# Second attention pass of the first layer rewritten as a three-iteration pipeline, with its norms applied on ScalarE, and fewer memsets in the first scatter

## The diff under test

B0 leaves the loop form and is written out over 13 iterations plus two of lead-in. In body j VectorE scales q of iteration j+2 and takes the statistics of msg of j+1 and of the output of j; TensorE does the products of j with the transposes and the msg product of j+1 between them. The two norms are applied by ScalarE, as y * x + offset, where VectorE used to apply them; VectorE makes the offset, -mean * y. The product with the sums of K goes through QT where it went through TM; the transposes use the PSUM banks 6 and 7, which were free here. Two small copies of the second sort come earlier. The constant PACED goes from 660 to 620.

```diff
-PACED = 660
+PACED = 620
...
+B0_PE = (named(0, *by_slot("mT", "h0")) + named(1, *by_slot("qT")) + named(0, *by_slot("h1"))
+         + named(1, *by_slot("msg")) + named(0, *by_slot("out")))
+B0_ACT = (named(0, *by_slot("mT", "h0")) + named(1, *by_slot("qT")) + named(0, *by_slot("h1"))
+          + named(1, *by_slot("m")) + named(0, *by_slot("oz")))
+B0_DVE = (named(2, *by_slot("prod", "den", "deneps", "denrec", "q"))
+          + named(1, *by_slot("stats", "mean"), *RSQRT, "offset")
+          + named(0, *by_slot("ox", "or", "ostats", "omean"), *["o" + x for x in RSQRT], "ooffset", *by_slot("og", "r")))
...
# ScalarE
+                for s in slots_of(j + 1):
+                    wait(act, b0_dve.done("offset", j + 1))
+                    hold(act)
+                    for t in range(2):
+                        ins = move(TM[s][:, t, :], ptok(PB[s])[:, t, :], ACT.Identity,
+                                   bias=OFFSET[:, s, t:t + 1], scale=RY[:, s, t:t + 1])
+                    ins.then_inc(*b0_act.add(f"m.{s}", j + 1))
...
# VectorE
-                for s in slots:
-                    normed(s, TM[s], ptok(PB[s]), 0)
-                    normed(s, TM[s], ptok(PB[s]), 1).then_inc(*dve_done.add("B0", "m", slots, s))
...
+                nc.vector.scalar_tensor_tensor(OFFSET[:, 0:n, :], MV[:, 0:n, :, 0], -1.0, y, ALU.mult, ALU.mult)\
+                    .then_inc(*b0_dve.add(pre + "offset", j))
...
# TensorE
-            def body_b0(i, slots):
-                for s in slots:
-                    wait(pe, dve_done.done("B0", "q", i, s))
-                    if not first(i):
-                        wait(pe, act_done.done("B0", "h1", i - 1, s))
-                    turn_tok(pfeat(PC[s]), QT[s]).then_inc(*pe_done.add("B0", "qT", slots, s))
...
+            def body_b0(j):
+                for s in slots_of(j):
+                    wait(pe, b0_act.done(f"m.{s}", j))
+                    wait(pe, b0_act.done(f"qT.{s}", j))
+                    turn_tok(pfeat(PSUMS[s]), TM[s]).then_inc(*b0_pe.add(f"mT.{s}", j))
+                for s in slots_of(j):
+                    wait(pe, b0_act.done(f"mT.{s}", j))
+                    wait(pe, f_loaded.done("B0", j, s))
+                    hidden(pfeat(PB[s]), w0_mix1, 0, ((FT[s], 0), (QF[s], 2))).then_inc(*b0_pe.add(f"h0.{s}", j))
+                for s in slots_of(j + 1):
+                    wait(pe, b0_dve.done(f"q.{s}", j + 1))
+                    turn_tok(pfeat(PSUMS[s]), QT[s]).then_inc(*b0_pe.add(f"qT.{s}", j + 1))
...
+            for j in range(-1, NP):
+                body_b0(j)
```

More of the change, by code:

```diff
@@ L71 @@
                dve=ahead(*LN, "z") + ["kmin", "qmin", "k", "q", "ctx"]),
-    "B0": dict(pe=["qT", "msg", "mT", "h0", "h1", "out"], act=["qT", "mT", "h0", "h1"],
-               dve=LN + ["m"] + ahead("prod", "den", "deneps", "denrec", "q") + ["ox", "or"]
-               + ["o" + x for x in LN] + ["oz", "og", "r"]),
+    "B0": dict(pe=[], act=[], dve=[]),
     "A1": dict(pe=[], act=[], dve=[]),
@@ L125, with by_slot @@
 YRING = 3
+def by_slot(*names):
+    return [f"{x}.{s}" for x in names for s in range(2)]
+B0_PE = (named(0, *by_slot("mT", "h0")) + named(1, *by_slot("qT")) + named(0, *by_slot("h1"))
[5 more added lines that the diff above has]
+          + named(0, *by_slot("ox", "or", "ostats", "omean"), *["o" + x for x in RSQRT], "ooffset", *by_slot("og", "r")))
 A1_PE = (named(0, "k.0", "k.1") + named(-1, "qT.0", "qT.1") + named(0, "q.0", "q.1", "kT.0", "kT.1")
@@ L475, in build @@
               .rearrange("p (t n) -> p t n", t=2) for s in range(2)]
+        QG = [rows[:, 2 * s:2 * s + 2, 0:CH] for s in range(2)]
+        OFFSET = sb("OFFSET", [T, 2, 2])
         spare, taken = srec[:, :, :].rearrange("p t c -> p (t c)"), [0]
@@ L558, in build @@
         ALL_TRANSFERS = [x2_read, x_loaded, z_loaded, q_loaded, f_loaded, q_stored, z_stored, f_stored, k_stored]
+        b0_pe, b0_act, b0_dve = (Steps(sem(f"b0_{n}"), names, NP)
+                                 for n, names in (("pe", B0_PE), ("act", B0_ACT), ("dve", B0_DVE)))
         c0_pe, c0_act, c0_dve = (Steps(sem(f"c0_{n}"), names)
@@ L663, in enter_c0 @@
         def enter_c0(engine):
-            for stages in (pe_done, act_done, dve_done):
-                wait(engine, stages.all("A1.0"))
+            for steps_done in (b0_pe, b0_act, b0_dve):
+                wait(engine, steps_done.end())
             for t in ALL_TRANSFERS:
@@ L686, in build @@
         GROUPED = (DECODED[0] + 8, DECODED[1] + 9)
-        BASED = tuple(x + 2 for x in GROUPED)
+        BASED = (GROUPED[0] + 2, GROUPED[1] + 4)
         WINDOW_STEPS = 10
         PLACE = 2 * NT + 6
-        BLOCKS = (10, 8)
+        BLOCKS = (10, 6)
         FIRST_COLUMNS = WINDOW * WINDOWS
@@ L785, in _, with load_q @@
             load("C0a", (w0_gnn1, byk(a["L0_gnn_W1"])), (w0_gnn2, byk(a["L0_gnn_W2"])))
-            def load_q(i, slots):
-                for s in slots:
-                    if not first(i):
-                        wait(sp, dve_done.done("B0", "q", i - 1, s))
-                    sp.dma_start(QR[s], tiles(q0_d)[:, bass.ds(4 * i + 2 * s, 2), :])\
-                        .then_inc(q_loaded.sems[s], 16)
-            def load_zx(i, slots):
-                for s in slots:
-                    if not first(i):
-                        wait(sp, dve_done.done("B0", "ox", i - 1, s))
-                    sp.dma_start(ZT[s], tiles(xn0_d)[:, bass.ds(4 * i + 2 * s, 2), :])\
+            def load_q(j):
+                for s in slots_of(j):
+                    if j:
+                        wait(sp, b0_dve.done(f"q.{s}", j - 1))
+                    sp.dma_start(QR[s], tiles(q0_d)[:, 4 * j + 2 * s:4 * j + 2 * s + 2, :])\
+                        .then_inc(q_loaded.sems[s], 16)
@@ L799, in load_zx, with load_f @@
+            def load_zx(j):
+                for s in slots_of(j):
+                    if j:
+                        wait(sp, b0_dve.done(f"ox.{s}", j - 1))
+                    sp.dma_start(ZT[s], tiles(xn0_d)[:, 4 * j + 2 * s:4 * j + 2 * s + 2, :])\
                         .then_inc(z_loaded.sems[s], 16)
-                    sp.dma_start(XC[s], tiles(a["x"])[:, bass.ds(4 * i + 2 * s, 2), :])\
+                    sp.dma_start(XC[s], tiles(a["x"])[:, 4 * j + 2 * s:4 * j + 2 * s + 2, :])\
                         .then_inc(x_loaded.sems[s], 16)
[L803 to L807, removed]
+            def load_f(j):
+                for s in slots_of(j):
+                    if j:
+                        wait(sp, b0_pe.done(f"h1.{s}", j - 1))
+                    sp.dma_start(FT[s], xT_d[2 * j + s:2 * j + s + 1, :, :].rearrange("u p (k n) -> p (u k) n", k=2))\
@@ L808, in load_f, with store_r @@
                         .then_inc(f_loaded.sems[s], 16)
[L810 to L813, removed]
+            def store_r(j):
+                for s in slots_of(j):
+                    wait(sp, b0_dve.done(f"r.{s}", j))
+                    sp.dma_start(tiles(r_d)[:, 4 * j + 2 * s:4 * j + 2 * s + 2, :], KT[s])\
                         .then_inc(k_stored.sems[s], 16)
@@ L816, in _ @@
             sp.wait_ge(blanked, 32)
[L817 to L837, removed]
+            load_q(0)
+            load_f(0)
+            load_zx(0)
+            load_q(1)
+            for j in range(-1, NP):
+                load_q(j + 3)
+                if j >= 0:
+                    load_f(j + 1)
+                    load_zx(j + 1)
+                    store_r(j)
@@ L1064, in _ @@
                 wait(pool, mark)
-            wait(pool, pe_done.all("A1.0"))
-            wait(pool, dve_done.all("A1.0"))
+            for steps_done in (b0_pe, b0_act, b0_dve):
+                wait(pool, steps_done.end())
             made(nc.gpsimd.memset(select, MASKED))
@@ L1169, in _ @@
             enter(act, "B0")
-            def body_b0(i, slots):
[L1172 to L1176, removed]
+            def body_b0(j):
+                for s in slots_of(j):
+                    wait(act, b0_pe.done(f"mT.{s}", j))
                     for k in range(2):
-                        ins = move(QF[s][:, k, :], pfeat(PA[s])[:, k, :], ACT.Identity,
+                        ins = move(QF[s][:, k, :], pfeat(PSUMS[s])[:, k, :], ACT.Identity,
@@ L1179, in body_b0 @@
                                    bias=col("b1", k), scale=col("g1", k))
[L1180 to L1187, removed]
+                    ins.then_inc(*b0_act.add(f"mT.{s}", j))
@@ new lines, in body_b0 @@
+                for s in slots_of(j):
+                    wait(act, b0_pe.done(f"h0.{s}", j))
+                    move(HT[:, s, 0:2, :], pfeat(PB[s]), ACT.Relu).then_inc(*b0_act.add(f"h0.{s}", j))
+                for s in slots_of(j + 1):
+                    wait(act, b0_pe.done(f"qT.{s}", j + 1))
+                    move(QG[s], pfeat(PSUMS[s])).then_inc(*b0_act.add(f"qT.{s}", j + 1))
+                for s in slots_of(j):
+                    wait(act, b0_pe.done(f"h1.{s}", j))
```

(179 more changed lines are left out.)

## The program it belongs to

```python
# two layers on a graph of 6250 nodes x 256 features and 100000 edges; here layer 0
xn = layernorm(x)
# message passing: agg[src] += xn[dst] * edge_weight, then a two-layer MLP
gnn = relu((xn + agg) @ gnn_W1 + gnn_b1) @ gnn_W2 + gnn_b2
# linear attention, 8 heads of 32
Q, K = elu(xn @ Wq) + 1, elu(xn @ Wk) + 1
KV, KS = sum over nodes of K v^T, sum over nodes of K          # first pass, A0
msg = ((Q @ KV) / (Q . KS + 1e-6)) @ Wm                        # second pass, B0, from here on
m   = layernorm(msg) * g1 + b1
h   = relu(concat([xn, m]) @ W1) @ W2
x1  = x + gnn + xn + layernorm(h) * g2 + b2
# then a routed feed-forward (32 experts), and layer 1 of the same make
```

## Where the time went without the edit

| what | value |
|---|---|
| time, median of 3 | 6441.45 us |
| profiled execution, own time | 6439.29 us |
| its span in the profile | 6437.5 us |
| granted TensorE clock, mean | 0.926 |
| PE busy | 5272.9 us, 82% |
| DVE (VectorE) busy | 3451.1 us, 54% |
| ACT (ScalarE) busy | 1311.5 us, 20% |
| POOL (GpSimd) busy | 4148.6 us, 64% |
| chain that ended last | PE 65%, POOL 15%, DMA 7%, DVE 6%, issue 5% |

### Profiler output for the unedited kernel

One profiled execution on the slowest core, in us unless ns is written; L12 is line 12 of the kernel. 1 busy time (PEld: TensorE's weight loads), 2 busy tenths in 40 slices (PEclk: granted clock), 3 DMA queues, 4 the chain that ended last, 5 costly groups with the idle time before them and its releaser, 6 DMA issues.

```text
span 6437.5 us, 88397 instructions
## 1 busy us (share of the span) xinstructions
PE 5272.9 (82%) x24977; PEld 4426.3 (69%) x24977; DVE 3451.1 (54%) x9881; ACT 1311.5 (20%) x2962; POOL 4148.6 (64%) x5009
## 2 busy tenths in 40 slices
PE   0066666149999999989999999899999999987794
PEld 0055555027777777768888788778887788866783
DVE  8887777134555555447445644464545644447223
ACT  0021111001111111124223422241112411111340
POOL 6988888875555555588888885407674066735106
PEclk9987888569999999999999999999999999998895
DMA  1032221033333333721101100213333144453324
GB/s 42 7 90 84 65 64 53 4 108 98 99 99 98 99 99 100 93 46 45 23 17 30 45 17 22 81 50 102 103 102 89 53 111 115 111 90 94 97 90 131
DMA packets 319778, 477.62 MB, mean 74 GB/s; under 512 B 99008, under 2 KB 240054, under 8 KB 319470
## 3 DMA queue, kind: packets, MB, share of 16 engines
q0 software_dynamic: 153136, 262.81, 16.7%
q1 hardware_dynamic: 166334, 211.17, 10.8%
HBM read 371.27 MB, written 102.33 MB: 74 GB/s over the span
## 4 chain that ended last, share of the span: by engine, by line
PE 65%; POOL 15%; DMA 7%; DVE 6%; issue 5%; ACT 1%; DVEq 1%; SPq 0%; POOLq 0%; ACTq 0%
PE bank L2412 17%; PE bank L2423 13%; POOL scratch_sorted L1040 10%; PE bank L2640 5%; PE bank L2473 5%; PE bank L2458 5%; PE bank L2622 5%; DMA scratch_sorted<-sb_FREE 4%; POOL sb_rest L1057 3%; PE bank L2909 3%; PE bank L2765 3%; PE bank L2403 2%; DMA sb_rows<-scratch_xn,sb_row_of 2%; PE bank L2951 1%; PE bank L2617 1%
## 5 line engine op out<-in xcount | busy, mean ns | idle before, releaser
L1047 POOL DMA_INDIRECT sb_rows<-scratch_xn,sb_row_of x1760 | 1721.5, 978 | 1432.6 <-PE bank L2458 605.5
L1040 POOL DMA_INDIRECT scratch_sorted<-sb_FREE x1564 | 1614.2, 1032 | 349.2 <-issue 271.5
L2423 PE MATMUL bank<-sb_work_FT,sb_W 128*128 128x250 f32 x4400 | 1007.3, 380 | 20.1 <-ACT sb_work_FT L1127 15.6
L1127 ACT ACTIVATE sb_HT<-bank,sb_cols 128x250 f32<-128x250 f32 x1333 | 553.7, 467 | 1991.4 <-PE bank L2622 1061.9
L2423 PEld LDWEIGHTS bank<-sb_work_FT,sb_W 128*128 128x128 f32 x4400 | 845.7, 193 | 135.0 <-ACT sb_work_FT L1127 23.3
L2412 PE MATMUL bank<-sb_W,sb_HT 128*125 128x256 f32 x4000 | 892.2, 379 | 0.7 <-ACT sb_HT L1127 0.7
L2412 PEld LDWEIGHTS bank<-sb_W,sb_HT 128*125 128x125 f32 x4000 | 751.7, 188 | 114.5 <-ACT sb_HT L1127 1.1
L2473 PE MATMUL bank<-sb_rows,sb_work_TM 128*125 128x257 f32 x1760 | 474.1, 393 | 206.9 <-DMA sb_rows<-scratch_xn,sb_row_of 204.4
L1057 POOL MEMSET sb_rest<- 128x320 f32 x1442 | 562.4, 390 | 0.8
L2473 PEld LDWEIGHTS bank<-sb_rows,sb_work_TM 128*125 128x125 f32 x1760 | 331.1, 192 | 281.3 <-issue 191.2
L1795 DVE TENSOR_TENSOR sb_FREE<-sb_FREE,bank 125x257 f32 x440 | 186.0, 423 | 627.4 <-PE bank L2458 591.0
(11 more groups left out here) (393 smaller groups left out, 7070.4 us busy)
## 6 DMA issues: line engine op xcount, KB each, us to landing
sb_rows<-scratch_xn,sb_row_of POOLq DMA_INDIRECT x1760, 2.8
scratch_sorted<-sb_FREE POOLq DMA_INDIRECT x1564
scratch_qT<-sb_work_QF SPq DMA_DIRECT2D x100, 250.0 KB
sb_work_QF<-scratch_qT SPq DMA_DIRECT2D x100, 250.0 KB
sb_work_XC<-in_x SPq DMA_DIRECT2D x50, 250.0 KB
sb_work_ZT<-scratch_xn SPq DMA_DIRECT2D x50, 250.0 KB
sb_W<-in_L_mix_W SPq DMA_DIRECT2D x9, 1024.0 KB
sb_work_XC<-scratch_zs SPq DMA_DIRECT2D x28, 256.0 KB, 2.7
```

What stands on the lines that cost most here:

```text
L1040: nc.gpsimd.indirect_dma_start(out=sorted_d[e], out_offset=bass.IndirectOffsetOnAxis(ap=pos[e][0:n, c:c + 1], axis=0), in_=rec[e][0:n, 2 * ...
L1047: nc.gpsimd.indirect_dma_start(out=rows[:, t % RING, 0:D], out_offset=None, in_=table, in_offset=bass.IndirectOffsetOnAxis(ap=row_of[:, t: ...
L1127: return nc.scalar.activation(dst, source, func, **k)
L2423: ins = nc.tensor.matmul(dst[:, b, :], w[:, k0 + k, 128 * (b0 + b):128 * (b0 + b) + 128], source[:, k, :], start=(n == 0), stop=(n == 2 * ...
```

## Expected

The prediction took GpSimd's indirect stores, not B0, to bound the kernel there. From 6441.45 us it took 10 for the memsets and 1 more, giving 6430 us, with 6418 to 6441 in 8 cases of 10.

## On the chip

The edit hardly moved the run time (-0.42%).

The changed kernel takes 6410.28 us (median of 4 runs, 6408.5 to 6417.94) against 6439.2 us for the kernel before (4 runs). The medians differ by 28.9 us. The ratio is 0.9958, with a 95% interval of 0.9944 to 0.9971: faster by 19 to 36 us. The forecast was 11 us off 6441.45, 6430 us with 6418 as its lower bound; the direction was right, the size was not.

The account below looks back on a forecast made before the run.

Parts of the forecast that it names:

- GpSimd's scatter bounds this stretch, and the pass is off the path: Around B0: GpSimd's 782 indirect stores set when the sorted list is read back, at 1337.62 us; B0 ends well before.
- The pass shrinks by about a fifth: In B0: overlapping VectorE and TensorE could give back a fifth or so of the pass, none of it on the path.
- 40 memsets fewer are worth 10 us: In GpSimd's scatter, by PACED: a store every 1.26 us without the memset instead of 1.51, 40 x 0.25 = 10 us.
- That sum of delays should stay about the same: GpSimd's stores under B0: VectorE's work delays them (1120 ns against 960 alone); packing the same work closer leaves the total.
- may relieve GpSimd by a few us: GpSimd's stores under B0: norms that leave VectorE read PSUM, possibly a few us of relief; 1 us in the sum.
- The way to the other side, denser transfers that hold up the stores: Stores under B0: 0.06 us more on some 300 loses 18 us against 10 gained, 6449 us; slower by over 0.2%: 0.06.

## Looking back

### Why the prediction had the direction right and the size wrong

The main cause of the gain: in the kernel before, VectorE applied the second norm of the pass from PSUM, and two multiplications and two additions with both inputs in SBUF started right behind it with no gap. In 12 of the 13 iterations they held one of GpSimd's indirect stores for 1.5 to 2.0 us longer than its usual 0.96, until the last of them was done: 22.2 us over the pass, and GpSimd's stores are the path there. With the norm on ScalarE, VectorE waits for it, and no store is held like that. With nothing changed but one wait put ahead of these multiplications in the kernel before, a gap of 0.12 us, the kernel took 6418.78 us against 6438.51, and the sorted list, which is read back when all stores have landed, was read back 15 us earlier. The pipeline without the fewer memsets took 6409.65 against 6428.72 on another chip, with the read-back 17.5 us earlier. With the pipeline kept and the norms applied on VectorE again, the held stores came back, and of the gain 6 us were left (6422.44 against 6428.72), about what the fewer memsets alone gave there (7 us).

- **GpSimd's scatter bounds this stretch, and the pass is off the path: right.** The read-back of the sorted list came 31.7 us earlier and the profiled span shrank by 30.8. With the norms back on VectorE the pass ended some 110 us earlier still, and the list was read back 29 us later than in the changed kernel.
- **The pass shrinks by about a fifth: wrong in size, without effect.** The last multiplication of the pass came at 1124.3 us instead of 1152.6, for a pass of about 530 us. In the changed pass VectorE waits 100 us for TensorE's transposes of q.
- **40 memsets fewer are worth 10 us: about right.** By the groups of GpSimd they gave 10.5 us (17.0 us less of memsets, 6.5 us more of idle time put down to issue). By the read-back they gave 14.2 us inside the pipeline (1305.9 against 1320.1 with the memsets put back) and 6.2 us in the kernel before, where more stores waited for landings (30.8 us against 26.4); there the time fell by 7 us, within the noise.
- **"That sum of delays should stay about the same" and the norms "may relieve GpSimd by a few us": the step that failed.** It entered the sum with 1 us and measured about 20: 21.5 in the changed kernel, where the stores' time fell from 847.3 to 830.3 us and their waits for landings from 26.4 to 21.9, and 17.5 by the read-back of the pipeline alone. The forecast took the delay as a sum that goes with VectorE's work. Half of what the stores in the pass took beyond 0.96 us each (22.2 of 41.8 us) came instead from one place in each iteration, where a missing gap decided and not the amount of VectorE's work: one wait took it away, with the same work. The trace of the kernel before shows it: every 41 us its chain of waits has a store with 7.9 to 8.8 us to its landing, where the others named there have about 6 to 7, and the mean of 1120 ns for a store hid one of 3 us among some 24. The small delays did stay about the same, as forecast: all other stores together had 19.6 us beyond 0.96 each before and 23.7 after.
- **The way to the other side, denser transfers that hold up the stores: did not happen.** Waits for landings fell.

The Trainium skill says in "SBUF — State Buffer", section "SBUF: two separate sides", that VectorE with two SBUF inputs and GpSimd, when it reads SBUF, take the shared ports as an exclusive lock for a whole instruction, and that the loser fully blocks. The trace agrees on who interferes: a store beside the norm from PSUM takes 0.96 us, one that starts beside a multiplication of two SBUF tensors 1.39 (in the kernel before with the one wait). It differs on how long: GpSimd did not get in between the instructions, but was held for four of them (2.99 us), and for six where six followed (4.41 us). The measurement decides here.

What stays open is which operation directly ahead makes the hold last. In the same iteration of the kernel before, one addition into the sort's table (L1525, 0.03 us behind the one before it) and four additions into KT follow each other with no gap, and the stores beside the four take 1.06 to 1.35 us:

```profile
770.50 1.29 DVE L1752 TENSOR_TENSOR sb_work_KT<-sb_work_ZT,sb_work_XC 125x512 f32<-125x512 f32 x2
771.70 1.29 DVE L1756 TENSOR_TENSOR sb_work_KT<-sb_work_KT,sb_rowB 125x512 f32<-125x512 f32 x2
770.96 1.06 POOL L1040 DMA_INDIRECT scratch_sorted<-sb_FREE  x1 [0.17 <-issue]
772.56 1.26 POOL L1040 DMA_INDIRECT scratch_sorted<-sb_FREE  x1 [0.17 <-issue]
```

In the changed kernel with VectorE made to wait for both of ScalarE's norms, four two-input operations in a row behind an idle VectorE held a store for one of them only (1.44 us). Both runs start behind a gap. But a run of two that starts with no gap behind a reciprocal in SBUF did not hold on either: in the kernel with the norms back on VectorE, a store that starts 0.24 us into the first of them is let in when that one is over (657.98 + 0.69 + 0.84 = 659.51; 658.22 + 1.28 = 659.50), although the second follows at once.

```profile
657.69 0.36 DVE L1775 RECIPROCAL sb_DN<-sb_DN 125x16 f32<-125x16 f32 x2
657.98 1.29 DVE L1778 TENSOR_TENSOR sb_work_QT<-sb_srec,sb_DN 125x512 f32<-125x512 f32 x2
658.22 1.28 POOL L1044 DMA_INDIRECT scratch_sorted<-sb_FREE  x1 [0.16 <-issue]
```

The cases in which a store was held throughout have VectorE's own PSUM-reading norm directly ahead with no gap; whether PSUM or the norm's per-partition operands matter was not tried.

### What to carry to other kernels

Where GpSimd's indirect transfers are the path, look at the longest of them and not at their mean, and set each beside what VectorE runs at that moment: a few long ones at one fixed place of an iteration can be as much as all the small delays together. Before a pass is rebuilt for that, try the small remedy: here one wait on the other engine, a gap of 0.12 us once an iteration, was worth 15 us by the read-back and 20 by the time, nearly as much as the whole pipeline (17.5 and 19). And shortening a stage off the path was worth nothing here: the pass ended 110 us earlier with the norms on VectorE, and the kernel was slower than with them on ScalarE.

### What the runs showed of the hardware that was not expected

An indirect store on GpSimd was held through a whole run of VectorE operations with two SBUF inputs, where the run started with no gap behind VectorE's norm from PSUM: 2.99 us with four, 4.41 us with six, 0.96 us alone. It ended 0.84 us after the last of them. A gap of 0.12 us ahead of the run, or a memset of one element per partition (0.06 us) inside it, lets the store in: 1.39 and 2.04 us. Runs of such operations that started behind a gap, or behind a reciprocal in SBUF, held a store for one operation only (up to 1.49 us).
